# Masks of the halved tiles by pairs of heads on VectorE, and a new order of steps, in a two-layer graph attention kernel

**Profile.** The page is one execution under the profiler, slowest core; times in us unless marked ns, Lnnn a source line. Parts: engine busy times, 40 slices in busy tenths (PEclk is TensorE's granted clock), DMA queues, the critical chain, the costliest instruction groups (busy, mean ns, idle before and its releaser), DMA issues.

```text
span 160.3 us, 2648 instructions; the slowest of 8 cores (159.2 to 160.3 us)
## 1 busy us (share of the span) xinstructions
PE 149.0 (93%) x932; PEld 92.5 (58%) x932; DVE 112.0 (70%) x238; ACT 95.5 (60%) x184; POOL 79.7 (50%) x87
## 2 busy tenths in 40 slices
PE   5999998999999889998799999999999999999870
PEld 1678877889787466576574355233323234859450
DVE  2146944698377999877769797868997341769873
ACT  3045538506845406069757797897997678967330
POOL 1000820923006804930019699979992370798930
PEclk9999999999999999999999999999999999999996
DMA  4799995000002841514306712660000000001032
GB/s 136 194 278 343 211 322 191 2 0 4 4 0 65 225 105 31 137 41 108 86 0 155 215 31 50 166 177 4 4 0 0 2 4 2 0 4 42 24 119 80
DMA packets 10045, 14.27 MB, mean 89 GB/s; under 512 B 2096, under 2 KB 6064, under 8 KB 10032
## 3 DMA queue, kind: packets, MB, share of 16 engines
q1 hardware_dynamic: 8496, 10.96, 24.0%
q0 software_dynamic: 1536, 3.15, 7.7%
HBM read 6.69 MB, written 1.05 MB: 48 GB/s over the span
## 4 chain that ended last, share of the span: by engine, by line
PE 78%; DVE 9%; ACT 8%; issue 2%; DVEq 0%; POOL 0%; POOLq 0%; ACTq 0%
PE scores L702 11%; PE misc L572 9%; PE misc L625 8%; PE denominators L737 7%; PE values L737 7%; PE misc L670 5%; PE misc L591 4%; PE misc L605 4%; PE scores L697 3%; PE misc L763 3%; PE scores L507 3%; PE values L728 2%; PE denominators L728 2%; PE misc L658 2%; ACT XNH L868 2%
## 5 line engine op out<-in xcount | busy, mean ns | idle before, releaser
L1083 DVE TENSOR_REDUCE mx<-misc 128x1 f32<-128x512 f32 x64 | 40.2, 681 | 4.7 <-PE misc L670 4.7
L436 POOL DMA_DIRECT2D KS<-K1H x32 | 16.1, 507 | 30.9 <-DVE K1L L1025 30.9
L1227 POOL TENSOR_TENSOR PR<-PR,ADJ 128x1024 f32<-128x1024 f32 x10 | 23.7, 2385 | 14.5 <-ACT PR L891 9.3
L891 ACT ACTIVATE PR<-scores 128x512 f32<-128x512 f32 x48 | 26.1, 596 | 8.0 <-PE scores L702 7.6
L702 PE MATMUL scores<-QS,KS 97*128 97x512 f32 x48 | 19.2, 463 | 0.0
L702 PEld LDWEIGHTS scores<-QS,KS 97*128 97x128 f32 x48 | 8.0, 187 | 15.6 <-ACT PR L891 7.8
L625 PE MATMUL misc<-U,P 128*128 128x257 f32 x64 | 15.2, 385 | 0.6 <-DVE X L1062 0.5
L670 PE MATMUL misc<-K1H,Q1H 32*128 32x512 f32 x64 | 13.1, 494 | 1.2 <-ACT ROWS L854 0.6
L914 ACT ACTIVATE scores<-ADJ 128x512 f32<-128x512 f32 x24 | 13.6, 612 | 0.0
L625 PEld LDWEIGHTS misc<-U,P 128*128 128x128 f32 x64 | 11.7, 189 | 3.1 <-issue 1.6
L1096 DVE TENSOR_TENSOR PR<-PR,ADJ 128x1024 f32<-128x1024 f32 x6 | 10.9, 1812 | 3.5 <-ACT PR L891 2.9
(11 more groups left out here) (172 smaller groups left out, 319.6 us busy)
## 6 DMA issues: line engine op xcount, KB each, us to landing
ADJ<-adj_t SPq DMA_DIRECT2D x2, 1024.0 KB, 12.3
KS<-K1H POOLq DMA_DIRECT2D x32, 64.0 KB, 2.3
QS<-Q1H SPq DMA_DIRECT2D x32, 64.0 KB, 2.2
P<-x_t SPq DMA_DIRECT2D x4, 256.0 KB, 7.7
X<-x SPq DMA_DIRECT2D x2, 512.0 KB, 13.9
KS<-K1L POOLq DMA_DIRECT2D x16, 64.0 KB, 2.3
QS<-Q1L SPq DMA_DIRECT2D x16, 64.0 KB, 2.4
out<-X SPq DMA_DIRECT2D x4, 256.0 KB, 2.4
```

What stands on the lines that cost most here:

```text
L436: queue.dma_start(stack[row:row + DK, PER_GROUP * group + h, :].bitcast(F32), src[part, group, :].bitcast(F32)).then_inc(loaded[g][group], ...
L891: act.activation(PR[quad % WEIGHT_BUFFERS][:, h, :], ST[n][:], ACT.Exp, scale=SCALE1).then_inc(exp_done, 1)
L1083: dve.tensor_reduce(mx1[g][:, group, h, t:t + 1], misc_bank(g, "max1", group, n)[:], AX.X, ALU.max, negate=True).then_inc(misc_drained["dv ...
L1227: pool.tensor_tensor(w, w, clipped, ALU.mult).then_inc(masked_pool, 1)
```

**Old kernel.**

| | before |
|---|---|
| median of 3 runs (lowest to highest) | 162.68 us (162.26 to 162.91) |
| profiled execution, its own time | 162.06 us |
| its span, slowest core (all cores) | 160.3 us (159.2 to 160.3) |
| PE busy | 149.0 us, 93% of the span |
| DVE busy | 112.0 us, 70% |
| ACT busy | 95.5 us, 60% |
| POOL busy | 79.7 us, 50% |
| masks on DVE (128x1024) | 6, mean 1.81 us |
| masks on POOL (128x1024) | 10, 2.37 to 2.41 us |
| PE's share of the chain of waits | 78% |

**Computes.**

```python
# layer 0
scores = where(adj == 0, -1e18, (x @ Wq0 + bq0) @ (x @ Wk0 + bk0).T / 16)
x1 = layernorm(x + where(adj == 0, 0, softmax(scores)) @ x @ Wc0) * gamma0 + beta0
# layer 1, for each of 8 heads
logits = q @ k.T / sqrt(32) + log(clip(adj, 1e-8))
out = concat(softmax(logits) @ v) @ Wo1.T + bo1
y = layernorm(x1 + out) * gamma1 + beta1
```

**Modification.** The masks of halved quads on VectorE are split in two instructions, each for two heads and each behind the exponential of those two heads. The list `ORDER` is arranged anew. VectorE's masks (graph, quad, pair) were (0,2,1), (0,3,0), (0,7,0), (1,2,0), (1,3,0), (1,11,0); they become (1,2,1), (1,3,1), (1,10,0), (1,11,0). GpSimd therefore has 12 masks in place of 10. The set of other steps is the same.

```diff
 ORDER = [
-    (0, 'prepare', 'folded'), (0, 'split', 0), (0, 'split', 1), (0, 'q0', 0), (0, 'prepare', 'bias'), (0, 'q0', 1),
+    (0, 'prepare', 'folded'), (0, 'split', 0), (0, 'split', 1), (0, 'prepare', 'bias'), (0, 'q0', 0), (0, 'q0', 1),
...
+    (0, 'prepare', 'rows'), (0, 'turn0', 3), (0, 'context0', 0), (0, 'context0', 1), (0, 'log'), (0, 'context0', 2),
...
-    (1, 'u', 1), (1, 'u', 2), (1, 'u', 3), (0, 'transpose', 0), (0, 'transpose', 1), (1, 'clip'), (1, 'floor'),
-    (1, 'score0', 0), (1, 'score0', 1), (0, 'ones_row'), (1, 'exp0', 0), (1, 'exp0', 1), (0, 'k1', 0), (0, 'q1', 0),
+    (1, 'u', 2), (0, 'norm0'), (1, 'u', 3), (0, 'transpose', 0), (0, 'transpose', 1), (1, 'floor'), (1, 'exp0', 0),
+    (1, 'score0', 0), (1, 'score0', 1), (1, 'clip'), (1, 'exp0', 1), (0, 'k1', 0), (0, 'q1', 0), (1, 'turn0', 0),
...
-    (1, 'context0', 0), (0, 'log'), (0, 'max1', 0, 5), (0, 'max1', 0, 6), (0, 'max1', 0, 7), (1, 'context0', 1),
...
-    (1, 'residual'), (0, 'scores1', 3, 0), (0, 'mrow1', 1), (0, 'scores1', 3, 1), (0, 'mask', 2, 1),
-    (0, 'seed1', 4, 0), (1, 'q1', 1), (1, 'max1', 0, 8), (1, 'max1', 0, 9), (1, 'max1', 0, 10),
+    (1, 'max1', 0, 4), (1, 'max1', 0, 5), (1, 'max1', 0, 6), (1, 'max1', 0, 7), (0, 'scores1', 3, 0),
+    (0, 'mrow1', 1), (0, 'scores1', 3, 1), (0, 'seed1', 4, 0), (1, 'residual'), (1, 'q1', 1),
...
-    (0, 'mask', 3, 0), (1, 'max1', 0, 12), (1, 'max1', 0, 13), (0, 'scores1', 4, 1), (0, 'values1', 1),
...
-    (0, 'denominators1', 5), (1, 'scores1', 0, 1), (0, 'mask', 7, 0), (0, 'values1', 5), (1, 'max1', 1, 12),
...
-    (1, 'max1', 1, 15), (1, 'scores1', 1, 0), (0, 'denominators1', 6), (1, 'seed1', 1, 1), (0, 'denominators1', 7),
-    (0, 'inverse', 1), (1, 'scores1', 1, 1), (0, 'normalise', 1), (0, 'values1', 6), (0, 'values1', 7),
+    (1, 'max1', 1, 15), (1, 'seed1', 1, 0), (1, 'scores1', 1, 0), (0, 'denominators1', 6), (0, 'denominators1', 7),
+    (1, 'seed1', 1, 1), (1, 'scores1', 1, 1), (0, 'values1', 6), (0, 'values1', 7), (1, 'ones_row'),
...
-    (1, 'project', 1), (0, 'norm1', 3), (1, 'scores1', 11, 0), (0, 'output', 1), (1, 'stats1', 0), (1, 'stats1', 1),
-    (1, 'values1', 8), (1, 'mask', 11, 0), (1, 'values1', 9), (1, 'values1', 10), (1, 'centre', 0),
-    (1, 'centre', 1), (1, 'finish', 0), (1, 'inverse', 2), (1, 'denominators1', 9), (1, 'denominators1', 10),
-    (1, 'denominators1', 11), (1, 'values1', 11), (1, 'part', 2), (1, 'part', 3), (1, 'low', 2), (1, 'low', 3),
-    (1, 'finish', 1), (1, 'stats1', 2), (1, 'stats1', 3), (1, 'ahead', 2), (1, 'ahead', 3), (1, 'project', 2),
-    (1, 'centre', 2), (1, 'centre', 3), (1, 'finish', 2), (1, 'finish', 3), (1, 'project', 3),
+    (1, 'mask', 10, 0), (1, 'mask', 11, 0), (1, 'scores1', 11, 0), (0, 'norm1', 3), (1, 'stats1', 0),
+    (1, 'stats1', 1), (1, 'centre', 0), (1, 'centre', 1), (1, 'inverse', 2), (1, 'part', 2), (1, 'part', 3),
+    (1, 'low', 2), (1, 'project', 1), (1, 'denominators1', 8), (1, 'denominators1', 9), (1, 'low', 3),
+    (1, 'values1', 9), (1, 'values1', 10), (1, 'values1', 11), (1, 'finish', 0), (1, 'finish', 1), (0, 'output', 0),
+    (0, 'output', 1), (1, 'stats1', 2), (1, 'stats1', 3), (1, 'denominators1', 10), (1, 'centre', 2),
+    (1, 'centre', 3), (1, 'denominators1', 11), (1, 'ahead', 2), (1, 'finish', 2), (1, 'finish', 3),
+    (1, 'ahead', 3), (1, 'project', 2), (1, 'project', 3),
 ]
...
             def mask(g, quad, pair):
 
                 dve.wait_ge(adj_clipped[g], 1)
+                if halved(g, quad):
+
+                    q = columns(half_of(quad))
+                    for n in range(2):
+                        dve.wait_ge(exp_done, tile_count(g, quad, n))
+                        w = PR[quad % WEIGHT_BUFFERS][:, 2 * n:2 * n + 2, q]
+                        clipped = ADJ[g][:, quad % T, q].unsqueeze(1).broadcast_to([P, 2, N // 2])
+                        mask = dve.tensor_tensor(w, w, clipped, ALU.mult)
+                    mask.then_inc(masked_dve, 1)
+                    return
                 dve.wait_ge(exp_done, tile_count(g, quad, 2 * pair + 1))
                 w, clipped = mask_operands(g, quad, pair)
                 dve.tensor_tensor(w, w, clipped, ALU.mult).then_inc(masked_dve, 1)
```

More of the change, by code:

```diff
@@ L35 @@
 ORDER = [
-    (0, 'prepare', 'folded'), (0, 'split', 0), (0, 'split', 1), (0, 'q0', 0), (0, 'prepare', 'bias'), (0, 'q0', 1),
[5 rows of a table removed]
-    (1, 'u', 1), (1, 'u', 2), (1, 'u', 3), (0, 'transpose', 0), (0, 'transpose', 1), (1, 'clip'), (1, 'floor'),
[36 rows of a table removed]
-    (0, 'project', 2), (1, 'high_output', 0), (0, 'project', 3), (0, 'stats1', 1), (0, 'stats1', 2),
[3 rows of a table removed]
-    (1, 'denominators1', 8), (1, 'inverse', 1), (1, 'scores1', 9, 0), (1, 'part', 0), (1, 'part', 1),
-    (1, 'ahead', 0), (1, 'low', 0), (1, 'low', 1), (1, 'scores1', 10, 0), (1, 'ahead', 1), (1, 'project', 0),
-    (1, 'project', 1), (0, 'norm1', 3), (1, 'scores1', 11, 0), (0, 'output', 1), (1, 'stats1', 0), (1, 'stats1', 1),
-    (1, 'values1', 8), (1, 'mask', 11, 0), (1, 'values1', 9), (1, 'values1', 10), (1, 'centre', 0),
-    (1, 'centre', 1), (1, 'finish', 0), (1, 'inverse', 2), (1, 'denominators1', 9), (1, 'denominators1', 10),
-    (1, 'denominators1', 11), (1, 'values1', 11), (1, 'part', 2), (1, 'part', 3), (1, 'low', 2), (1, 'low', 3),
-    (1, 'finish', 1), (1, 'stats1', 2), (1, 'stats1', 3), (1, 'ahead', 2), (1, 'ahead', 3), (1, 'project', 2),
-    (1, 'centre', 2), (1, 'centre', 3), (1, 'finish', 2), (1, 'finish', 3), (1, 'project', 3),
+    (0, 'prepare', 'folded'), (0, 'split', 0), (0, 'split', 1), (0, 'prepare', 'bias'), (0, 'q0', 0), (0, 'q0', 1),
[40 rows of a table added]
+    (0, 'project', 1), (1, 'normalise', 0), (1, 'inverse', 0), (1, 'scores1', 7, 0), (1, 'seed1', 8, 0),
+    (1, 'high_output', 0), (0, 'project', 2), (0, 'project', 3), (1, 'values1', 4), (1, 'values1', 5),
[4 rows of a table added]
+    (1, 'low', 0), (1, 'ahead', 0), (1, 'low', 1), (1, 'scores1', 10, 0), (1, 'ahead', 1), (1, 'project', 0),
+    (1, 'mask', 10, 0), (1, 'mask', 11, 0), (1, 'scores1', 11, 0), (0, 'norm1', 3), (1, 'stats1', 0),
[5 more added lines that the diff above has]
+    (1, 'ahead', 3), (1, 'project', 2), (1, 'project', 3),
 ]
```

**Predicted.** The prediction took TensorE as the limit from 98 to 131 us. Its sum, 1.6 - 0.2 - 0.6 = 0.8 us over 162.68, gave about 163.4, leaned towards the gains to 163.2 us, range 161.2 to 165.0.

**Outcome.** New time over old: 1.080, so slower.

The changed kernel takes 175.69 us (175.28 to 176.20, 4 runs) against 162.80 us (162.26 to 163.08, 4 runs) of the kernel before on the same chip: a ratio of 1.080, 95% interval 1.076 to 1.084. The forecast was 163.2 us. In some executions of three of the experiments some cores ran at a granted clock of about 0.82 and the time was over 10 us longer; these are left out of all times, which leaves two of four with the subtraction earlier, one of five with forced gaps (whose rows are of an undisturbed core of another) and four of five with the subtraction last.

The account below looks back on a forecast made before the run.

Parts of the forecast that it names:

- TensorE is the limit from 98 to 131 us: Where the change acts, TensorE is busy 32.98 of 33.00 us; its matmuls stay the same, only its waits can change.
- GpSimd's backlog: GpSimd's queue from 90.66 us ends its last mask at about 121.1; TensorE wants it at 119.5, waiting about 1.6 us.
- VectorE is relieved: Three graph 0 masks leave VectorE; time saved ahead of TensorE's wait for the last mask only lengthens it; no separate size.
- Gains of 0.2 at the end and 0.6 ahead of the scores: Masks of tiles 10 and 11 by pairs save 0.2; earlier clipping and logarithm close half of 1.2 us, 0.6.
- The other side, 161.2 us if the gaps closed: Gaps ahead of scores (2 us) and tail (0.5) close, backlog costs 1 us; faster by over 0.5% had chance 0.27.
- the likeliest side: Whole kernel slower by over 0.5%, chance 0.40, against 0.33 for within 0.5% and 0.27 for faster.
- the 0.8 us summed up: Net loss over the whole kernel: 1.6 - 0.2 - 0.6 = 0.8 us over 162.68.

**Why the prediction was wrong.**

The main cause: three masks of graph 0, given from VectorE to GpSimd, filled GpSimd's queue without a gap, and the new order brought a VectorE subtraction with two inputs in SBUF to VectorE in the middle of it, at 112.7 us. It was held out until GpSimd paused at 122.6 us and took 10.43 us in place of 1.07; the row maxima behind it came late; TensorE waited 8.3 us and then worked 9.2 us at a granted clock of 0.50, its 1.2 GHz level. These two make 12.5 of the 13.2 us by which the span grew. With only that subtraction moved behind the last row maximum, and all twelve GpSimd masks kept, the kernel took 163.1 to 164.0 us; with a gap forced behind each GpSimd mask 165.8 us (one run); with the three masks back on VectorE 162.29 us (one run); with the masks moved but the old order 163.61 us; with the old masks and the early subtraction 162.49 us (one run). The kernel before took 162.15 to 162.25 us beside them.

Point by point:

- *TensorE is the limit from 98 to 131 us, so a new wait there is paid in full.* Held: from 133 to 164 us, at full clock again, TensorE was busy 31.00 of 31.00 us and won nothing back.
- *GpSimd's backlog makes TensorE wait about 1.6 us for the last mask of graph 0.* The mechanism held and the size was near. In the changed kernel that mask ended at 120.3 us (121.1 forecast; the residual ahead of it, counted at 5.7 us, took 4.8), but the wait did not show, because TensorE was late by more. With the subtraction moved behind the row maxima TensorE waited 0.83 us for it. With the masks moved in the old order it waited 1.48 us for an earlier mask, that of key tile 3.
- *VectorE is relieved, and what that saves only lengthens the wait.* This is the step that failed. GpSimd's queue was priced as lateness for those who wait for its masks, and not as something that holds out VectorE; this term, put at nothing, measured 10.43 us for one subtraction in place of 1.07, of which TensorE waited 8.3. The kernel before had the sign of it in its masks on VectorE. Two of the six, from VectorE's timeline:

```profile
101.30 1.22 DVE L1096 TENSOR_TENSOR PR<-PR,ADJ 128x1024 f32<-128x1024 f32 x1
...
115.70 3.10 DVE L1096 TENSOR_TENSOR PR<-PR,ADJ 128x1024 f32<-128x1024 f32 x1
```

The first ran while GpSimd issued DMAs, the second began while GpSimd ran its residual. Of the six, the two that met no GpSimd mask or residual took 1.22 and 1.23 us; the other four took 1.46 to 3.10 us, and each ended 1.1 us after the GpSimd instruction that it had met. The mean of 1.81 us in the page hides this. That the low output step had moved from behind the fifteenth row maximum to behind the seventh was not noticed.
- *The clock.* The sum had no term for it. After 8.3 us without matmuls the clock was 0.50 for 9.2 us, which cost 4.2 us. After the wait of 0.83 us, with the subtraction moved, it stayed at 1.00.
- *Gains of 0.2 at the end and 0.6 ahead of the scores.* Neither showed in the time. At 111.6 us the slowest cores of the two kernels stood within 0.06 us of each other; averaged over the eight cores the changed kernel began to multiply by graph 0's first inverse denominators 0.3 us earlier (at 107.5 against 107.8 us). At the end, with the three masks put back, TensorE's wait of 0.47 us was gone and the last store was issued 0.9 us earlier, but the stores, now close together, took 3.8 us to land in place of 2.4: the whole took 162.29 against 162.25 us.
- *The other side, 161.2 us if the gaps closed*, did not come. Slower was the likeliest side in the forecast, for the sake of the wait for the last mask, and without the hold-out it would have come about as forecast (163.1 to 164.0 us with the subtraction moved). The loss that came, sixteen times the 0.8 us summed up, is nearly all of another cause, so that its side agrees is luck. (0.8 over 162.68 is 163.5, not 163.4; nothing hangs on it.)

The Trainium skill bears on the failed step: the page "SBUF — State Buffer", section "Who interferes with whom", says that a VectorE instruction with two SBUF inputs contends with a GpSimd instruction that reads SBUF, and that one with at most one SBUF input, outside the two-port modes, does not. The traces agree with both: 10.43 us for the subtraction, and 0.75 us, as for the others of its kind, for a VectorE step with one of its two tensors in PSUM that ran at 100.20 us while GpSimd went from a mask into its residual. The page's "Summary: rules for kernel authors" says that the second one to issue blocks until the first finishes; here it blocked until four masks and half of a residual had finished, and the measurement decides.

**What to carry to other kernels.**

When work goes to GpSimd, look not only at who waits for its result but at whether its queue still has gaps, and which VectorE steps with two SBUF inputs fall into the full stretch; let nothing that TensorE needs stand behind such a step, or break GpSimd's queue with a wait of its own (here 165.8 us, against 163.1 to 164.0 us with the step moved). An operation whose times in the trace spread from 1.2 to 3.1 us is telling of a wait inside it: take the shortest as its cost, and ask for the others what ran beside them. A step that moves a few places in a generated order can matter more than the steps that the change is named for, so compare the order of every engine that is said to be relieved.

**What the runs showed of the hardware.**

- VectorE's subtraction did not get in at the boundary between two GpSimd instructions when the second had long been ready: in the changed kernel it let the boundaries at about 113.3, 115.7, 118.0 and 120.2 us go by, and got in only where GpSimd paused for less than 0.1 us for its own result. With a pause put behind every mask it got in at the first one (1.74 us). In the two kernels where the next mask had been released about 0.5 us before it was due, VectorE got in as well (0.93 and 0.96 us); that the late release is the reason is not shown.
- A subtraction that reached VectorE 1.07 us ahead of GpSimd's masks, during the last key DMA issues, was held out too. A VectorE mask of the kernel before ran at full speed (1.22 us) beside the first of these DMA issues. Why the one got in and the other did not was not settled.
- The clock fell to 0.50 in the stretch behind a stop of 8.3 us, and TensorE's steps took about twice as long with it (3.64 in place of 1.92 us for a pair of denominators). Behind a wait of 2.0 us, in the kernel with forced gaps, a pair of value sums took 3.57 us too, at 0.57 from 122 to 126 us, while after 0.83 and 1.48 us the clock in the rows stayed at 1.00.
